# Audio tower: frames in aligned column parts, the weight pack behind six chunks, fold and weight splits later

## The diff under test

The frames come in five parts of 2, 4, 4, 4 and 2 chunks, whose borders are rounded up to multiples of 1024 columns (4 KB of a row); the pack is issued on SyncE's queue between the second and the third part. The row sums move behind chunk 6 on VectorE, the widened biases on ScalarE from behind chunk 4 to behind chunk 9. The two early fold products stand behind chunk 13 and wait for the four centring steps alone; the rest of the fold waits for all ten. The first two of eight weight splits on GpSimd move behind the normalization, and nine fillers stand ahead of chunk 0 where there were six.

```diff
-FRAME_PARTS = (1, 1, 2, 3, 3, 3, 3)
+FRAME_PARTS = (2, 4, 4, 4, 2)
+PACK_AT = 2
+CENTRED = 4
+ALIGN = 1024
-FOLD = 10
+FOLD = 13
-WARM = (8, 5, 8, 3, 8, 11, 6, 8, 8, 4)
+WARM = (8, 5, 8, 3, 8, 11, 9, 8, 8, 4)
+        def aligned(c):
+            return min(-(-c * CH // ALIGN) * ALIGN, B_ALL * T)
# SyncE
-            for n, s_part_in in zip(FRAME_PARTS, s_frames):
-                cols = slice(at * CH, (at + n) * CH)
+            for k, (n, s_part_in) in enumerate(zip(FRAME_PARTS, s_frames)):
+                if k == PACK_AT:
+                    sp.dma_start(pack[:, :], A["pack"]).then_inc(s_pack, 16)
+                cols = slice(aligned(at), aligned(at + n))
# GpSimd
-            for k in range(2):
-                split_weights(k)
             pool.wait_ge(s_bn, CONV_CH + 2)
...
-            split_weights(2)
+            for k in range(2):
+                split_weights(k)
             pool.wait_ge(s_token, 16)
             rotate(0)
-            for k in range(3, 6):
+            for k in range(2, 6):
                 split_weights(k)
# ScalarE
-            act.dma_start(pack[:, :], A["pack"]).then_inc(s_pack, 16)
...
-                if c == 4:
+                if c == 9:
                     act.wait_ge(s_pack, 16)
# VectorE
-            dve.wait_ge(s_pack, 16)
-            V.tensor_reduce(vecs[:, 11:12], wdq, AX.X, ALU.add).then_inc(s_rowsum, 1)
-            V.tensor_reduce(vecs[:, 13:14], wdkv[:, 0:KV_PROJ], AX.X, ALU.add).then_inc(s_rowsum, 1)
             for c in range(CONV_CH):
                 dve.wait_ge(s_relu, c + 1)
                 V.bn_stats(bn[:, c, :], relu_out(c)).then_inc(s_bn, 1)
+                if c == 6:
+                    (the same wait and the two row sums)
# TensorE
                 pe.wait_ge(s_fold_lo, 2)
+                pe.wait_ge(s_prepared, PREPARED)
                 mm(bank(5, D, D), yq_t[:, :], wq_g[:, 0:D], start=True, stop=True)
...
                 if c == FOLD:
-                    pe.wait_ge(s_prepared, PREPARED)
+                    pe.wait_ge(s_prepared, CENTRED)
```

More of the change, by code:

```diff
@@ L650, in _ @@
                 V.bn_stats(bn[:, c, :], relu_out(c)).then_inc(s_bn, 1)
+                if c == 6:
+                    dve.wait_ge(s_pack, 16)
+                    V.tensor_reduce(vecs[:, 11:12], wdq, AX.X, ALU.add).then_inc(s_rowsum, 1)
+                    V.tensor_reduce(vecs[:, 13:14], wdkv[:, 0:KV_PROJ], AX.X, ALU.add).then_inc(s_rowsum, 1)
                 if c == FOLD + 1:
```

## The program it belongs to

```python
# x: [32, 256, 23]
xc = concatenate([x[:, i:i + 252, :] for i in range(5)], -1)      # 115 inputs a frame
h = relu(einsum('btf,of->bto', xc, W) + b)                        # [32, 252, 128]
mean, var = over all batches and times, per channel
h = (h - mean) * rsqrt(var + 1e-5) * gamma + beta
h = h + attention(layernorm(h))     # low-rank q (64) and kv (85), 8 heads, causal, rotary parts
h = h + moe(layernorm(h))           # 8 experts, top 2, 128 -> 256 -> 128, gelu
```

## Where the time went without the edit

| what | value |
|---|---|
| time, median of 3 | 175.94 us (175.83 to 176.03) |
| profiled execution: its own time | 174.76 us |
| profiled execution: spans of the cores | 169.4 to 172.8 us |
| TensorE busy (of the page's span, 172.0 us) | 155.4 us, 90% |
| VectorE, ScalarE, GpSimd busy | 94.4, 77.9, 37.2 us |
| first layer, L1018: matmuls | 17.8 us |
| fillers, L1007 | 31.3 us |
| DMA share from 5 to 25 us (core 2) | 0.91 to 1.01 |

### Its profile

One profiled execution on the slowest core, in us unless ns is written; L12 is line 12 of the kernel. 1 busy time (PEld: TensorE's weight loads), 2 busy tenths in 40 slices (PEclk: granted clock), 3 DMA queues, 4 the chain that ended last, 5 costly groups with the idle time before them and its releaser, 6 DMA issues.

```text
span 172.0 us, 2348 instructions; the slowest of 8 cores (169.4 to 172.8 us)
## 1 busy us (share of the span) xinstructions
PE 155.4 (90%) x835; PEld 95.5 (56%) x835; DVE 94.4 (55%) x232; ACT 77.9 (45%) x136; POOL 37.2 (22%) x84
## 2 busy tenths in 40 slices
PE   6669999989979879998997988969999999999992
PEld 1124447457737647576563644848766656665540
DVE  4034778456897496676461261563563792236551
ACT  3125864316363036736345463877456834443000
POOL 8171005808154012502305161000200000000000
PEclk9956999699999999999999999999999999999999
DMA  5999994000000000000000000000000000001001
GB/s 137 233 257 253 226 327 167 0 4 4 0 2 0 5 1 0 2 4 0 2 4 2 0 0 4 0 2 0 0 0 4 0 0 0 0 0 60 0 0 60
DMA packets 2483, 7.56 MB, mean 44 GB/s; under 512 B 437, under 2 KB 1473, under 8 KB 2217
## 3 DMA queue, kind: packets, MB, share of 16 engines
q1 hardware_dynamic: 2185, 6.86, 14.4%
q10 hardware_dynamic: 288, 0.57, 1.3%
HBM read 6.88 MB, written 0.52 MB: 43 GB/s over the span
## 4 chain that ended last, share of the span: by engine, by line
PE 80%; DVE 8%; DMA 5%; ACT 3%; issue 2%; SPq 0%; DVEq 0%; ACTq 0%
PE ps L1247 16%; PE ps L1007 11%; PE ps L1018 9%; PE ps L982 7%; PE ps L984 6%; PE ps L983 6%; DMA frames<-in_frames_dram 5%; PE ps L1060 4%; PE ps L1149 2%; PE ps L1230 2%; PE ps L1095 2%; PE ps L1098 2%; PE ps L1124 2%; PE ps L1174 1%; DVE neg_max L760 1%
## 5 line engine op out<-in xcount | busy, mean ns | idle before, releaser
L1007 PE MATMUL ps<-idle 128*128 128x512 bf16 x107 | 31.3, 412 | 1.3 <-DVE idle L634 1.3
L941 DVE TENSOR_TENSOR act_f<-act_f,ps 128x1008 f32<-128x1008 f32 x16 | 19.2, 1203 | 19.8 <-PE ps L1230 17.5
L1247 PE MATMUL ps<-act_f,w 128*128 128x504 f32 x64 | 29.5, 586 | 0.0
L592 ACT ACTIVATE act_f<-ps,ffn_pack 128x504 f32<-128x504 f32 x32 | 20.8, 682 | 16.1 <-PE ps L984 15.9
L1018 PE MATMUL ps<-frames,conv_in 120*128 120x504 f32 x32 | 17.8, 710 | 3.5 <-DMA frames<-in_frames_dram 3.2
L760 DVE TENSOR_REDUCE neg_max<-ps 126x2 f32<-126x504 f32 (+1 forms) x24 | 15.4, 676 | 4.6 <-PE ps L1098 2.8
L1247 PEld LDWEIGHTS ps<-act_f,w 128*128 128x128 f32 x64 | 11.9, 189 | 9.9 <-issue 8.9
L1007 PEld LDWEIGHTS ps<-idle 128*128 128x128 bf16 x107 | 10.3, 105 | 11.6 <-issue 3.9
L982 PE MATMUL ps<-xh,w_hi 128*128 128x504 f32 x32 | 16.2, 507 | 0.0
L487 ACT ACTIVATE p<-ps 126x504 f32<-126x504 f32 x24 | 13.0, 588 | 5.6 <-PE ps L1121 3.8
L1018 PEld LDWEIGHTS ps<-frames,conv_in 120*128 120x128 f32 x32 | 7.0, 231 | 13.7 <-DMA frames<-in_frames_dram 6.6
(11 more groups left out here) (219 smaller groups left out, 235.6 us busy)
## 6 DMA issues: line engine op xcount, KB each, us to landing
frames<-in_frames_dram SPq DMA_DIRECT2D x4, 708.8 KB, 15.0
w_raw<-in_we_dram SPq DMA_DIRECT2D x1, 1024.0 KB, 18.7
w<-in_we_dram SPq DMA_DIRECT2D x1, 1024.0 KB, 20.5
pack<-in_pack_dram ACTq DMA_DIRECT2D x1, 493.0 KB, 7.1
frames<-in_frames_dram SPq DMA_DIRECT2D x2, 236.2 KB, 4.7
frames<-in_frames_dram SPq DMA_DIRECT2D x1, 472.5 KB, 8.6
out_dram<-total SPq DMA_DIRECT2D x1, 252.0 KB, 2.1
out_dram<-total SPq DMA_DIRECT2D x2, 126.0 KB, 1.8
```

Source lines behind the costliest of these rows:

```text
L592: act.activation(act_f[p][:, half, :], bank(UP + 2 * (n % 2) + half, D, CH), ACT.Gelu, bias=be1[:, 2 * e + half:2 * e + half + 1]).then_in ...
L941: V.tensor_tensor(act_f[p][:, :, :], act_f[p][:, :, :], share, ALU.mult).then_inc(s_weighed, 1)
L1007: mm(bank(k, 128, 512), idle[:, 0:128], idle[:, :], start=True, stop=True)
L1247: last = mm(bank(DOWN[c], D, CH), w2[:, cols], act_f[n % ACTS][:, half, :], start=False, stop=e == EXPERTS - 1 and half == 1)
```

## Forecast, written ahead of the run

Up to the first statistics the kernel was taken as bound by the frames' arrival, then by TensorE's pace. A gain of 1.2 us at chunk 2 less 0.3 us for moved work gave about 0.9 us: 174.9 us, range 173.2 to 176.6.

## Timing with the edit

Slower: a run takes 1.8% more time than it did.

The changed kernel is slower: 178.93 us (median of 4, 178.15 to 179.88) against 175.99 us (median of 4), ratio 1.0178, 95% interval 1.0127 to 1.023. The profiled execution took 179.06 us.

A forecast was written before the change was run, and what follows sets the result against it.

The forecast's parts named there:

- Freeing 493 KB starts chunk 2 at 9.6 to 10 us: At chunk 2: moving the pack out of the way of chunks 2 to 5 starts it 0.8 to 1.2 us earlier.
- Chunk 0 waits to about 5.2 us for twice the bytes: At the first frames: chunk 0 starts at about 5.2 us; chunk 1 ends by about 9 us, before chunk 2's data.
- An earlier chunk 2 reaches the end, since TensorE is in order: From chunk 2 to the statistics: the gain, about 0.9 us net, lies on the path that sets the end.
- The moved copies and row sums cost 0.3 us: On VectorE: the fold's copies behind chunk 14 and the row sum behind chunk 6 are charged 0.3 us.
- The fillers ahead of the statistics take 0.38 us each: Between the fold and the first statistics: eleven fillers follow back to back at about 0.38 us each.
- An earlier fast pace gains: On TensorE's chunks: the fast pace comes about 0.8 to 1.2 us earlier; if the clock rises earlier still, 2 us or more.
- The weight splits cost nothing: On GpSimd: the moved weight splits go into idle time and cost nothing.
- The sum, 0.9 us: Over the path to the statistics: 1.2 us gained less 0.3 us charged, about 0.9 us faster.
- The way to the other side: the four-chunk part lands at 11.5 us, 176.8 us: Behind chunk 1: a late four-chunk landing widens the gap, the pace rises later, 176.8 us; chance of slower 0.20.

## Looking back

### Why the prediction was wrong

The kernel got 1.8% slower where 0.6% faster was forecast. Two causes were found: the cut of the frames, and the group of other moves.

**The main cause: wide parts.** The frames now come in parts of 2, 4, 4, 4 and 2 chunks, where they came in seven of 1 to 3. With the changed kernel's frames cut into eight parts of two chunks (4096-byte rows) instead, and nothing else changed, the loss falls from 1.0178 to 1.0038. With the new cut alone put into the kernel before, it is 1.0144. The second kind of evidence is in the trace. Four chunks can start only when the fourth has landed, so six chunks and two products, 5.92 us, stand behind the last wait for frames: on core 3 that wait ends at 24.63 us, and the fold (the products of the attention weights behind chunk 15) starts at 30.55. In the mean of eight cores the fold starts at 28.67 us, before at 26.25, with parts of two chunks at 25.84. The frames also came later: the last ones land at 24.6 us in the mean, before at 23.1, with parts of two chunks at 23.0. From 5 to 25 us the two cores of a pair (0 and 1, 2 and 3, and so on) got 453 to 470 GB/s together, before 481 to 530, with parts of two chunks 501 to 537, and one core of each pair started the fold 2.0 to 3.2 us behind the other. How much of the loss is the rate and how much the number of chunks that land at once, these runs don't price apart.

**The second cause: the other moves together.** With all loads as before and the moved products, row sums, biases and weight splits and the nine fillers kept, the kernel took 177.20 us beside 175.65 us, ratio 1.0104 (1.0059 to 1.015). No run takes these moves apart in that kernel; the trace points to the stretch around the fold, as the fourth step below says. The two costs don't add up to 1.0178. With wide parts the two moved products stand behind the last wait wherever they are: put back behind chunk 10 in the changed kernel, they left the ratio at 1.0172.

The pack's new place may cost as well. With the old seven parts and the pack behind seven chunks on their queue the kernel took 178.41 us, ratio 1.0167 (1.0106 to 1.0229), and the pairs got only 471 to 480 GB/s; with the pack at the start, all else the same, it took 177.20 us, 1.0104 (1.0059 to 1.015), and they got 483 to 499. The intervals overlap, so this is not shown. It does show that a low rate comes without wide parts too.

The steps of the prediction, one by one:

- *Freeing 493 KB starts chunk 2 at 9.6 to 10 us.* This failed first. Chunk 2 starts at 10.34 to 13.69 us over the cores, 11.83 in the mean; in the kernel before the mean was 10.69. The pack does take time from chunk 2, but the new cut gave back more than that. With the old cut, moving the pack behind seven chunks brought chunk 2 from 10.79 to 8.61 us; with the new cut, the other moves and the pack behind six together brought it from 13.19 to 11.83. The cut put the bytes back: the pack went, and chunks 4 and 5 came into the same part as chunk 2. Chunks 0 to 5 and the convolution weights are 1.54 MB; before, chunks 0 to 3, these weights and the pack were 1.53 MB. The sum took the rate of the old transfers, 238 GB/s from 5 to 10 us, and gave it to new ones, which got 205 to 223.
- *Chunk 0 waits to about 5.2 us for twice the bytes.* It waited to 5.88 to 8.87 us. Chunk 1 was still through before chunk 2's data came, so this alone did not set the end.
- *An earlier chunk 2 reaches the end, since TensorE is in order.* This failed too, and matters more. It holds only where TensorE never waits again. In the changed kernel it waits again at chunk 6 (to 20.39 us on core 3) and on seven of eight cores at chunk 10 (to 24.63 us on core 3), and there the fold's start is that landing plus 5.92 us, whatever chunk 2 did. With the new cut and the pack at the start the fold began at 28.68 us in the mean, with the pack behind six chunks at 28.67, though chunk 2 was 1.36 us earlier.
- *The moved copies and row sums cost 0.3 us.* Mis-sized, and one term was put at nothing, the clock. With the old loads kept, the moves made the fold 0.80 us later and the stretch from the fold to the first statistics 1.16 us longer, in the mean of eight cores. Of the 0.80 us, 0.56 us is a later landing of the last frames, which one execution doesn't tie to the moves, and 0.24 us is a longer way from that landing to the fold, where the two products now stand. Of the 1.16 us, 0.45 us shows on every core whose clock holds (6.49 against 6.04), 0.39 of it the wait for VectorE's copies; the rest is the clock. Late in the fold or just behind it the granted clock fell from 1 to 0.5 (from 2.4 to 1.2 GHz) in five cores of eight, in three before; ahead of the fall TensorE ran the small products of the fold. A fall costs 1.7 us (7.70 against 6.04), on two of the five cores 2.7 to 2.9. In the changed kernel six cores have it. That the moves cause the falls is not shown: over the profiled executions here 37 of 56 cores have it with the products behind chunk 13, and 11 of 24 with them behind chunk 10. But over all executions of the pair with the old loads the mean granted clock is 0.976 with the moves and 0.989 before.
- *The fillers ahead of the statistics take 0.38 us each.* The eleven that were read, 4.22 us on core 2, ran while the granted clock was 0.5; on core 1, where it held, the same eleven took 2.53 us. The cost of the clock behind the fold lay in that row and was not priced.
- *An earlier fast pace gains.* It was reached early with the old cut and the pack behind seven chunks: chunks 0 to 6 were done by 15 us on core 3. Then TensorE stood idle for 2.52 us, the granted clock fell to 0.5, and chunks 7 and 8 went at the slow pace (1.84 and 1.55 us). That kernel had 1.0167. Pace ahead of the landings buys a wait.
- *The weight splits cost nothing.* Near enough: from the statistics to the end it is 138.71 us in the mean after and 138.55 before. With the old loads and with parts of two chunks it is 138.89 and 138.92, so up to 0.4 us may lie there; no run moves the splits alone.
- *The sum, 0.9 us.* It took the upper end of its own 0.8 to 1.2 us at chunk 2, and the forecast of 174.9 us lies 0.1 us below what the sum gives from 175.94.
- *The way to the other side: the four-chunk part lands at 11.5 us, 176.8 us.* The right sign and the right object. It priced only the gap at chunk 2; the same happens again at chunks 6 and 10, later and with more behind it.

Two pages of the Trainium skill bear on the rates. The Trainium skill's page "HBM Reference", in "Specifications (TRN2)", says that two NeuronCores share the bandwidth of a domain and asks for measurements with both running. The traces fit that: in the changed kernel one core of each pair got its first part 1.7 to 2.9 us before the other, cores 0, 2, 4 and 7, and with the fourth part split it was cores 0, 2, 5 and 6. The rates are 446 to 537 GB/s a pair, not the about 716 that it states for a domain. The Trainium skill's page "DMA: Bandwidth & Descriptors", in "Bandwidth", advises batching transfers to 1 MiB or more, from one core running alone. Here kernels with 983,040-byte parts on eight cores were fed slower than the one with 491,520-byte parts (453 to 470, and 461 to 473 on that one's chip, against 501 to 537 GB/s a pair), and the measurement decides. The same page of the Trainium skill, in "Queues, rings and completion order", says that an engine takes turns between queues by packets. That fits the convolution weights on the other queue: they land 0.2 to 0.8 us behind the first part of the frames in both kernels, 3.4 to 4.0 us after issue before and 5.0 to 8.0 us in the changed one. Put first on the same queue they took 1.9 to 2.9 us, and the kernel was no faster (1.0235).

What stays open: whether it is the 8 KB row or the size of the whole transfer that lowers the rate, how much of the loss is the rate and how much the chunks that land at once, what the pack's place costs, which of the other moves costs, and why the clock falls behind the fold on some cores.

### What to carry to other kernels

Where a stage consumes what is landing, look for the last landing that the consumer waits for, and count the bytes ahead of it and the work behind it; gains ahead of that landing are lost in the wait. Making transfers larger can move that landing later and put more work behind it, and with all cores loading it may lower the rate as well. Work that stands in the shadow of a wait for data isn't always free to move behind the last data; here some 0.24 us of it showed.

### What was not expected

- Eight cores loading in parts of two chunks with 4096-byte rows moved 501 to 537 GB/s a pair, in parts of up to four chunks with 8192-byte rows 453 to 470, with rows of 4032 and 8064 bytes 446 to 469, and in the old parts of one to three chunks with the pack behind seven of them 471 to 480.
- In the changed kernel one core of each pair falls behind from the first transfer on, a part of two chunks: chunk 0 starts at 5.89 and 7.95 us on cores 0 and 1, 5.93 and 8.87 on 2 and 3, 5.88 and 7.69 on 4 and 5, 8.19 and 6.27 on 6 and 7; before, at 4.20 to 4.86 on all eight. The four-chunk parts are not needed for it: with all parts of two chunks it starts at 5.83 to 8.15 us, and that kernel lost only 0.4%.
- Moving one 65 KB load ahead of the frames made it land 2.5 to 5.5 us sooner, core by core, and the whole kernel no sooner.
